# Step places from differences of the edge tables, and a new order of TensorE's products ahead of a graph kernel's counting loop

## The chip, the core and the metric

One core of a Trainium2 chip runs the whole program. The metric is the device time of one execution in microseconds (us); less is better. TensorE is PE in the profile, VectorE DVE, ScalarE ACT, GpSimd POOL, SyncE SP.

## What is computed

Two blocks of a graph network on 3125 nodes with 256 features and 50000 edges; `dst` is sorted and falls mostly on low node numbers.

```python
def _gcn_conv(x, src, dst, W, b, n):
    xw = x @ W
    deg = jax.ops.segment_sum(ones, dst, num_segments=n) + 1.0
    dinv = jax.lax.rsqrt(deg)
    msg = xw[src] * (dinv[src] * dinv[dst])[:, None]
    return jax.ops.segment_sum(msg, dst, num_segments=n) + (dinv * dinv)[:, None] * xw + b
# block 1: x = layernorm(x + conv(relu(conv(relu(conv(x, W1)), W2)), W3))
# block 2: h = x @ W_neigh; keep the 32 largest of each row; sum over edges, over the degree
#          x = layernorm(x + x @ W_self + neigh)
```

Both blocks use the same edges, so the kernel first turns the edge list into a dense matrix of edge counts, held in `AT`, and every aggregation is then a product with it.

## The kernel before

**The counting loop.** The targets are cut into 158 windows of 20 nodes (`WIN`, `NW`), the sorted edges into 391 groups of 128 (`GE`, `NG`). A step is one group seen from one window; there are `NSTEP` = 548 places for them. Each step is one TensorE product (L1230) of a one-hot of the source's place (`lohot`) with a one-hot of a key made of source tile and target (`keyhot`), summed in PSUM in one bank for each window. DVE writes the one-hots in `hots`: one `lohot` for each 8 steps (L849) and one `keyhot` for each step (L852), up to `RING` = 8 steps ahead of PE (`s_cnt`). ACT evacuates the windows in pairs, from the middle outwards, with a copy into `AT` (L667) and a clearing of the two banks (L672), which frees them (`s_free`). SP turns that into leave for the steps (`s_go`, L435 to L437). The first pair takes 5 steps, the second 6.

**What stands ahead of the loop.** The kernel must find for each step its group, its key and its source columns. That is done on all engines in one long chain with no DMA in it but the two edge lists:

- SP loads `dst`, ACT loads `src` into `ints`, each in three DMAs (`load_edges`, L399 to L405). They count up `s_dst` and `s_src`. Behind `dst` SP issues the weights, the biases and x.
- POOL makes constants (L547 to L574): `ident`, `iota_s`, `gidx`, `places`, a matrix `ahead`, `iota_key`, `iota_lo`, and the ones in `lohot`. `s_pc` counts three points in them.
- DVE makes small tables from them (L782 to L793), then the window of each group's last edge (L800, L801: `windows`), `away` and the four `evhot` (L803 to L807), and releases PE by `s_lasts` and `s_win`. It makes `wd16` and `dm` (L811, L813), `begun` from PE's sums (L816 to L819), `key16` and `lo16` (L823, L825), and for each half of the steps (`PIECES` = 2) from the path sums eight one-hots over groups `started` and `ended` (L837, L838) and their difference `grouphot` (L841).
- PE multiplies ones 40 times (`run_ahead`, L1142), finds the previous group's window (L1150, L1151), counts the window starts (L1136 to L1136, 12 small products, `s_cols`), multiplies ones 8 times, sums the path places (L1164, L1166) and windows (L1171), the rows of banks, gates and ends for the sequencers (L1176 to L1184, `s_rows`), and then takes the tables at each step: 24 products of 276 columns (L1193), 12 for each half, four (one for each 128 groups) for each of the three tables `q16` (window, key, source column).
- DVE turns the last into `stepkey` (L859, L860), ACT into `steplo` (L653) and the tables of the sequencers (L648 to L650, `s_tab`). PE waits for all of it, then opens the banks with 8 products of one column (L1202), and the loop begins.

Behind the loop come four passes of aggregation (L1256, L1266) with the dense layers between them, bound by TensorE. Everything ahead is serial with them, since they need `AT`.

All order here is written by hand: each engine runs its instructions in the order of the text and waits on counting semaphores.

## Time and profile before

| | us |
|---|---|
| median of 3 runs | 857.68 (857.44 to 859.85) |
| the profiled execution | 859.56 |
| its span | 857.7 |
| mean granted clock of TensorE | 0.982 of full |

The profile is a trace of one execution. Its page gives busy shares, the chain of work that ended last, and groups of instructions; further views give the chain of waits, the timeline of an engine and a table by stretches. Times are counted from the start of the span. A row of a timeline or of the chain of waits begins with the start and the length in us; a row with xN merges N instructions, and lengths of pipelined instructions overlap. The stretch that the change touches is the first 24 us; the loop runs from there to 209 us.

A granted clock of 1.00 is 2.4 GHz of TensorE, 0.50 is 1.2 GHz.

### The profile page before, as it was taken

The numbers are of one execution on the slowest core, as the hardware profiler recorded it, in microseconds if no ns is written. First come the engines' busy times: TensorE is split into PE (matmuls) and PEld (weight loads), VectorE is DVE, ScalarE is ACT, GpSimd is POOL, SyncE is SP. The second block draws the span as 40 slices with busy tenths as digits, with TensorE's granted clock in tenths as the row PEclk, the third lists the DMA queues.
The fourth block names the chain that finished last, engine by engine and source line by source line (L and its number), as shares of the span: only waits on it lengthen the run. The fifth ranks groups of instructions, "written<-read, shape, count | busy, mean of one in ns | idle before, by whom it ended". The sixth has DMA issues, their size and how long they took to land.

```text
span 857.7 us, 15728 instructions
## 1 busy us (share of the span) xinstructions
PE 802.1 (94%) x5203; PEld 559.7 (65%) x5203; DVE 456.1 (53%) x1450; ACT 217.6 (25%) x321; POOL 76.3 (9%) x134
## 2 busy tenths in 40 slices
PE   8877778888999999999999999999999999989996
PEld 4433344444554555546555446998989998989996
DVE  7999999999732112123121222267676876343222
ACT  2799999852300101010000000011111111000000
POOL 2000000002000000000000000123233222011000
PEclk6899999999999999999999999999999999999999
DMA  8000000001000000240100024103112252122110
GB/s 203 21 2 1 1 1 2 1 4 20 26 25 7 25 25 10 68 96 1 31 5 20 25 56 117 31 21 89 31 50 72 62 130 68 37 78 74 49 47 24
DMA packets 37693, 35.48 MB, mean 41 GB/s; under 512 B 3591, under 2 KB 37560, under 8 KB 37635
## 3 DMA queue, kind: packets, MB, share of 16 engines
q1 hardware_dynamic: 37221, 34.51, 15.6%
q8 instruction: 35, 0.57, 0.3%
q10 hardware_dynamic: 414, 0.20, 0.1%
q14 instruction: 23, 0.19, 0.1%
...
## 4 chain that ended last, share of the span: by engine, by line
PE 69%; DVE 25%; issue 3%; ACT 2%; POOL 1%; DVEq 0%; ACTq 0%; SPq 0%; POOLq 0%
PE P L1256 29%; PE P L1266 26%; DVE SX L852 14%; DVE lohot L849 4%; PE P L1322 4%; PE P L1377 3%; PE P L1305 2%; PE P L1230 1%; ACT AT L667 1%; DVE SX L1106 1%; DVE B L1100 1%; PE P L1193 1%; DVE SX L1035 1%; PE P L1365 1%; DVE stats L1042 1%
## 5 line engine op out<-in xcount | busy, mean ns | idle before, releaser
L1266 PE MATMUL P<-SX,AT 125*125 125x256 f16 x2500 | 278.4, 274 | 2.2 <-DVE SX L1035 2.2
L1266 PEld LDWEIGHTS P<-SX,AT 125*125 (+1 forms) x2500 | 275.3, 137 | 3.8 <-issue 2.4
L1256 PE MATMUL P<-AT,SX 125*128 (+2 forms) x1400 | 269.8, 352 | 0.3 <-DVE SX L902 0.3
L1256 PEld LDWEIGHTS P<-AT,SX 125*128 125x128 f16 x1400 | 127.6, 97 | 135.1 <-DVE SX L902 0.4
L1230 PE MATMUL P<-SX,lohot 128*128 128x500 f16 x548 | 148.8, 401 | 36.9 <-DVE SX L852 19.3
L852 DVE TENSOR_SCALAR SX<-SX 128x500 f16<-128x500 f16 x548 | 149.3, 349 | 1.3 <-PE P L1230 0.9
L1230 PEld LDWEIGHTS P<-SX,lohot 128*128 128x128 f16 x548 | 76.5, 145 | 108.5 <-issue 89.6
L967 DVE SCALAR_TENSOR_TENSOR SX<-P,tabs,SX 125x256 f16<-125x256 f32 (+1 forms) x50 | 20.9, 478 | 129.7 <-ACT SX L699 129.7
L667 ACT ACTIVATE AT<-P 128x1000 f16<-128x1000 f32 x79 | 78.2, 990 | 31.5 <-PE P L1230 31.5
L699 ACT ACTIVATE SX<-P,tabs 125x256 f16<-125x256 f32 (+1 forms) x50 | 19.8, 475 | 243.5 <-PE P L1322 243.5
L672 ACT ACTIVATE P<-zero 128x1000 f32<-128x1000 f32 x75 | 75.5, 1007 | 7.1 <-ACT AT L667 0.4
L1035 DVE SCALAR_TENSOR_TENSOR SX<-P,tabs,SX 125x256 f32<-125x256 f32 x50 | 21.7, 474 | 78.4 <-PE P L1266 74.1
L977 DVE TENSOR_SCALAR SX<-P 128x1000 f16<-128x1000 f32 (+1 forms) x14 | 15.2, 1089 | 68.5 <-PE P L1256 41.8
L849 DVE TENSOR_TENSOR lohot<-SX 128x1000 f16<-128x1000 f16 x69 | 46.8, 678 | 1.5 <-PE P L1230 1.3
...
L1100 DVE MAX8 B<-SX 125x8 f32<-125x256 f32 x100 | 37.6, 415 | 9.8 <-ACT SX L725 9.3
L1106 DVE MATCH_REPLACE8 SX<-B,SX 125x256 f32<-125x256 f32 x100 | 40.2, 409 | 0.2 <-issue 0.2
L1377 PE MATMUL P<-W,DG 128*125 128x512 f16 x150 | 34.6, 379 | 1.0 <-DVE DG L1076 1.0
L740 ACT ACTIVATE SX<-SX 125x256 f16<-125x256 f32 (+1 forms) x25 | 9.6, 417 | 86.4 <-DVE SX L1110 86.4
L986 DVE TENSOR_TENSOR SX<-P,SX 128x1000 f16<-128x1000 f32 (+1 forms) x7 | 7.6, 1087 | 43.7 <-ACT SX L690 43.7
L1029 DVE TENSOR_SCALAR SX<-SX,mv,rstd 125x256 f32<-125x256 f32 x50 | 18.9, 419 | 18.6 <-POOL rstd L591 18.6
L1377 PEld LDWEIGHTS P<-W,DG 128*125 128x125 f16 x150 | 20.0, 136 | 11.1 <-DVE DG L1076 1.2
(158 smaller groups left out, 386.6 us busy)
## 6 DMA issues: line engine op xcount, KB each, us to landing
...
```

The costliest lines, as they stand in the source:

```text
L667: act.activation(ATw[:, :, HW - 1 - j:HW + j + 1:2 * j + 1, :].rearrange("p t b c -> p b t c"), P[:, b:b + 2, 0:KEYS].rearrange("p b (t c) ...
L672: act.activation(P[:, b:b + 2, 0:KEYS], zero32[:, :].unsqueeze(2).broadcast_to([128, 2, KEYS]), ACT.Copy).then_inc(s_free, 2)
L849: dve.tensor_tensor(lohot[:, s // LOS % LORING, 0:TR, :], iota_lo, steplo[:, s:s + LOS].unsqueeze(1).broadcast_to([128, TR, LOS]), ALU.is_ ...
L852: dve.tensor_scalar(keyhot[:, s % RING, :], iota_key, stepkey[:, s:s + 1], None, ALU.is_equal).then_inc(s_hots, 1)
L1035: last = dve.scalar_tensor_tensor(ring_tile(k, j), P[0:TR, bank + j // 2, (j % 2) * D:(j % 2 + 1) * D], scale[:, bass.ds(t0 + j, 1)], ring ...
L1100: dve.max(top8[0:TR, v, r, :], row).then_inc(s_topk, 1)
L1106: dve.match_replace(neigh_left[v], top8[0:TR, v, r, :], row, GONE).then_inc(s_topk, 1)
L1230: pe.matmul(Pf[:, bass.ds(bank[s % LOADS], KEYS)], lohot[:, s // LOS % LORING, :, s % LOS], keyhot[:, s % RING, :], start=False, stop=True ...
L1256: last = pe.matmul(P[:, 2 * (k % 2) + h, 0:nt * TR], lhs, rhs, start=first and u == 0 and a == 0, stop=final and u == n - 1 and a == 1)
L1266: last = pe.matmul(P[0:TR, bank + j // 2, (j % 2) * D:(j % 2 + 1) * D], lhs, rhs, start=first and u == 0 and a == 0 and j % 2 == 0, stop=f ...
L1322: last = pe.matmul(P[0:TR, 6 + j // 2, (j % 2) * D:(j % 2 + 1) * D], hT[:, a, kt, j * TR:(j + 1) * TR], w, start=kt == 0 and (a, b) == PRO ...
L1377: last = pe.matmul(P[0:TR, 6 + slot2(k, j), :], x1T[:, slot2(k, j), a, h, :], W4p[h][b], start=h == 0 and (a, b) == PRODUCTS[0], stop=h == ...
```

## The change

The place of a step in the tables is no longer picked by a one-hot over groups. Each table is replaced by its differences from group to group, and a step's value is the sum of the differences of all groups that have started. So `ended` and `grouphot` are gone, and `started` alone is the right side of the 24 products. The differences come from TensorE: for each of the three tables two products with a matrix `less16` (1 on the diagonal, -1 beside it; one of 512 columns, one of 384 that joins the blocks of 128 groups), which ACT copies to `q16` from PSUM.

Beside that: `iota_lo` is now made by ACT and `iota_key` by DVE, both from `iota_s`, which POOL makes first; POOL's other constants come in a new order, `ident` behind the matrix. `wd16` is made by ACT. `dst`'s last DMA goes to ACT's queue ahead of those of `src`. PE's order is new: the ends row stands ahead of the path sums, the difference products stand between the sums, the other rows between the two halves of the 24 products. The 40 products on ones are 30, and the 8 are 14 and stand behind the 24 products. PSUM banks are dealt anew.

```diff
-AHEAD = (40, 8)
+AHEAD = (30, 14)
...
-    KB, LB, WB, CB, HB2 = (4, 7), (5, 0), (6, 1), (0, 1), (6, 7)
-    ROW, COL = ((2, 96), (3, 0)), 480
-    ENDS, GATES, PREV = (2, 0), (3, 280), (5, 0)
+    KB, LB, WB, CB, HB2 = (5, 7), (1, 0), (4, 6), (0, 1), (6, 0)
+    QB = (5, 7, 4)
+    ROW, COL = ((2, 96), (3, 0)), (1, 500)
+    ENDS, GATES, PREV = (2, 0), (3, 280), (0, 500)
...
-            load_edges(sp, 1, dst, s_dst)
+            load_full(sp, 1, dst, s_dst)
+            sp.wait_ge(s_dc, 1)
+            load_left(sp, 1, dst, s_dst)
...
+            pool.iota(iota_s, pattern=[[1, NS]], base=0, channel_multiplier=0,
+                      allow_small_or_imprecise_dtypes=True).then_inc(s_pc, 1)
+            pool.iota(gidx, pattern=[[128, GK]], base=0, channel_multiplier=1, allow_small_or_imprecise_dtypes=True)
+            for c, (base, up) in enumerate(((1, 2), (-1, -2), (0, 2))):
+                last = pool.iota(places[:, c:c + 1], pattern=[[1, 1]], base=base, channel_multiplier=up,
+                                 allow_small_or_imprecise_dtypes=True)
+            link(last)
+            pool.memset(places[0:1, 1:2], HW - 1.0).then_inc(s_pc, 1)
...
+            link(pool.memset(less[:, :, :], 0.0))
+            link(pool.affine_select(out=less[:, 0, :], in_=less[:, 0, :], compare_op=ALU.not_equal, fill=-1.0,
+                                    base=1, pattern=[[-1, 128]], channel_multiplier=1))
+            pool.affine_select(out=less[:, 0, :], in_=less[:, 0, :], compare_op=ALU.not_equal, fill=1.0,
+                               base=0, pattern=[[-1, 128]], channel_multiplier=1)
+            pool.affine_select(out=less[:, 1, :], in_=less[:, 1, :], compare_op=ALU.not_equal, fill=-1.0,
+                               base=-127, pattern=[[-1, 128]], channel_multiplier=1).then_inc(s_pc, 1)
             link(pool.memset(ident[:, :], 0.0))
...
-            link(pool.iota(iota_key, pattern=[[1, KEYS]], base=1, channel_multiplier=0,
-                           allow_small_or_imprecise_dtypes=True))
...
-            load_edges(act, 0, src, s_src)
+            act.wait_ge(s_dc, 1)
+            load_last(act, 1, dst, s_dst)
+            load_full(act, 0, src, s_src)
+            load_left(act, 0, src, s_src)
+            load_last(act, 0, src, s_src)
+            act.wait_ge(s_pc, 1)
+            act.activation(iota_lo, iota_s[:, 0:TR].unsqueeze(2).broadcast_to([128, TR, LOS]), ACT.Copy
+                           ).then_inc(s_ilo, 1)
+            act.wait_ge(s_dst, 16 * 3)
+            act.activation(edge16[:, 2, :], ints[:, 1, :], ACT.Copy, bias=WHOLE - (WIN - 1) / (2.0 * WIN),
+                           scale=1.0 / WIN).then_inc(s_wd, 1)
...
+            def copy_differences(n, q):
+                act.wait_ge(s_diff, n)
+                act.activation(q16[:, q, :, :].rearrange("p k e -> p (k e)"), P[:, QB[q], 0:GX], ACT.Copy
+                               ).then_inc(s_q16, 1)
+            def copy_lo(p):
+                act.wait_ge(s_places, p + 1)
+                act.activation(steplo[:, p * PS:(p + 1) * PS], P[:, LB[p], 0:PS], ACT.Copy).then_inc(s_tlo, 1)
+            copy_differences(1, 2)
             for p in range(PIECES):
                 act.wait_ge(s_path, p + 1)
                 act.activation(path16[:, p * PS:(p + 1) * PS], P[:, CB[p], 0:PS], ACT.Copy).then_inc(s_p16, 1)
+            copy_differences(2, 0)
             for p in range(PIECES):
                 act.wait_ge(s_path, PIECES + p + 1)
                 act.activation(win16[:, p * PS:(p + 1) * PS], P[:, HB2[p], 0:PS], ACT.Copy).then_inc(s_w16, 1)
+            copy_differences(3, 1)
+            copy_lo(0)
             act.wait_ge(s_rows, 1)
             for p, (b, c) in enumerate(ROW):
                 act.activation(bank_at[0:1, p * PS:(p + 1) * PS], P[0:1, b, c:c + PS], ACT.Copy)
             act.activation(gate_at[0:1, :], P[0:1, GATES[0], GATES[1]:GATES[1] + NGATE], ACT.Copy)
             act.activation(ends_at[0:1, :], P[0:1, ENDS[0], ENDS[1]:ENDS[1] + HW], ACT.Copy).then_inc(s_tab, 1)
-            for p in range(PIECES):
-                act.wait_ge(s_places, p + 1)
-                act.activation(steplo[:, p * PS:(p + 1) * PS], P[:, LB[p], 0:PS], ACT.Copy).then_inc(s_tlo, 1)
+            copy_lo(1)
...
+            dve.tensor_scalar(iota_key, iota_s[:, 0:KEYS], 1.0, None, ALU.add)
+            dve.wait_ge(s_pc, 2)
...
+            dve.wait_ge(s_pc, 3)
+            dve.tensor_copy(less16[:, :, :], less).then_inc(s_less, 1)
...
-            link(dve.tensor_scalar(wd16, dsti, 1.0 / WIN, WHOLE - (WIN - 1) / (2.0 * WIN), ALU.mult, ALU.add))
-            dve.tensor_tensor(gend, windows, gidx, ALU.add)
-            link(dve.scalar_tensor_tensor(dm, wd16, -float(WIN), dsti, ALU.mult, ALU.add))
+            link(dve.tensor_tensor(gend, windows, gidx, ALU.add))
+            dve.wait_ge(s_prev, 1)
+            b, c = PREV
+            link(dve.scalar_tensor_tensor(gprev, gend, -1.0, P[:, b, c:c + GK], ALU.add, ALU.subtract))
+            dve.wait_ge(s_wd, 1)
+            dve.scalar_tensor_tensor(dm, edge16[:, 2, :], -float(WIN), ints[:, 1, :], ALU.mult, ALU.add)
...
-            dve.scalar_tensor_tensor(key16, hi16, float(WIN), dm, ALU.mult, ALU.add)
+            dve.scalar_tensor_tensor(edge16[:, 0, :], hi16, float(WIN), dm, ALU.mult, ALU.add).then_inc(s_edge16, 1)
             dve.wait_ge(s_lows, 1)
-            dve.tensor_tensor(lo16, lows, srci, ALU.add)
-            dve.wait_ge(s_prev, 1)
-            b, c = PREV
-            link(dve.scalar_tensor_tensor(gprev, P[:, b, c:c + GK], -1.0, gidx, ALU.add, ALU.add))
+            dve.tensor_tensor(edge16[:, 1, :], lows, ints[:, 0, :], ALU.add).then_inc(s_edge16, 1)
...
-                    dve.tensor_scalar(ended[:, k, piece(p)], path16[:, piece(p)], gend[:, k:k + 1], None, ALU.is_gt)
                     last = dve.tensor_scalar(started[:, k, piece(p)], path16[:, piece(p)], gprev[:, k:k + 1], None,
                                              ALU.is_gt)
-                link(last)
-                dve.tensor_tensor(grouphot[:, :, piece(p)], started[:, :, piece(p)], ended[:, :, piece(p)],
-                                  ALU.subtract).then_inc(s_hot, 1)
+                last.then_inc(s_hot, 1)
...
-            run_ahead(AHEAD[0])
+            def differences(q):
+                pe.matmul(P[:, QB[q], 0:GX], less16[:, 0, :], edge16[:, q, :], start=True, stop=False)
+                pe.matmul(P[:, QB[q], GE:GX], less16[:, 1, :], edge16[:, q, 0:GX - GE],
+                          start=False, stop=True).then_inc(s_diff, 1)
+            run_ahead(AHEAD[0], 3)
+            pe.wait_ge(s_pc, 3)
             pe.wait_ge(s_lasts, 1)
-            pe.wait_ge(s_pc, 2)
             b, c = PREV
-            pe.matmul(P[:, b, c:c + GK], ahead[:, 0, :], last2[:, 1:GK + 1], start=True, stop=False)
...
-            run_ahead(AHEAD[1])
+            b, c = ENDS
+            ended_in(P[0:1, b, c:c + HW], lambda n, k: one16[0:n, 0:1], lambda n, k: evhot[0:n, k, 2:NW + 1:2], False)
+            pe.matmul(P[0:1, b, c:c + HW], one16[0:1, 0:1], iota_s[0:1, 2:NW + 1:2], start=False, stop=True
+                      )
+            pe.wait_ge(s_less, 1)
+            pe.wait_ge(s_wd, 1)
+            differences(2)
             pe.wait_ge(s_begun, 1)
             for p in range(PIECES):
                 pe.matmul(P[:, CB[p], 0:PS], one16[0:1, :], iota_s[0:1, p * PS:(p + 1) * PS], start=True, stop=False)
@@ -1166,33 +1218,44 @@
                     last = pe.matmul(P[:, CB[p], 0:PS], jumps[:, q:q + 1].broadcast_to([HW, 128]),
                                      begun[:, q, p * PS:(p + 1) * PS], start=False, stop=q == 1)
                 last.then_inc(s_path, 1)
+            pe.wait_ge(s_edge16, 1)
+            differences(0)
             for p in range(PIECES):
+                if p == 1:
+                    pe.wait_ge(s_p16, 1)
                 for q in range(2):
                     last = pe.matmul(P[:, HB2[p], 0:PS], hops16[:, q:q + 1].broadcast_to([HW, 128]),
                                      begun[:, q, p * PS:(p + 1) * PS], start=q == 0, stop=q == 1)
                 last.then_inc(s_path, 1)
+            pe.wait_ge(s_edge16, 2)
+            differences(1)
+            def places_of(p):
+                pe.wait_ge(s_hot, p + 1)
+                for n, (q, b) in enumerate(((2, WB), (0, KB), (1, LB))):
+                    pe.wait_ge(s_q16, n + 1)
+                    if p == 1 and n == 0:
+                        pe.wait_ge(s_w16, PIECES)
+                    for k in range(GK):
+                        n = GL if k == GK - 1 else 128
+                        last = pe.matmul(P[:, b[p], 0:PS], q16[0:n, q, k, :], started[0:n, k, p * PS:(p + 1) * PS],
+                                         start=k == 0, stop=k == GK - 1)
+                last.then_inc(s_places, 1)
+            places_of(0)
             for p, (b, c) in enumerate(ROW):
                 for q in range(2):
                     pe.matmul(P[0:1, b, c:c + PS], banks16[:, q:q + 1], begun[:, q, p * PS:(p + 1) * PS],
                               start=q == 0, stop=q == 1)
             b, c = GATES
             for q in range(2):
-                pe.matmul(P[0:1, b, c:c + NGATE], one16[0:HW, 0:1], begun[:, q, GATE - 1:NS:GATE],
-                          start=q == 0, stop=q == 1)
-            b, c = ENDS
-            ended_in(P[0:1, b, c:c + HW], lambda n, k: one16[0:n, 0:1], lambda n, k: evhot[0:n, k, 2:NW + 1:2], False)
-            pe.matmul(P[0:1, b, c:c + HW], one16[0:1, 0:1], iota_s[0:1, 2:NW + 1:2], start=False, stop=True
-                      ).then_inc(s_rows, 1)
-            for p in range(PIECES):
-                pe.wait_ge(s_hot, p + 1)
-                pe.wait_ge(s_w16, PIECES)
-                for q, b in ((2, WB), (0, KB), (1, LB)):
-                    for k in range(GK):
-                        n = GL if k == GK - 1 else 128
-                        last = pe.matmul(P[:, b[p], 0:PS], q16[0:n, q, k, :], grouphot[0:n, k, p * PS:(p + 1) * PS],
-                                         start=k == 0, stop=k == GK - 1)
-                last.then_inc(s_places, 1)
+                last = pe.matmul(P[0:1, b, c:c + NGATE], one16[0:HW, 0:1], begun[:, q, GATE - 1:NS:GATE],
+                                 start=q == 0, stop=q == 1)
+            last.then_inc(s_rows, 1)
+            places_of(1)
+            pe.wait_ge(s_tlo, 1)
+            run_ahead(AHEAD[1], LB[0])
```

On PE, in the kernel before, the stretch from the second group of products on ones to the opening of the banks:

```order
L1142 MATMUL P<-one 128x128 x8
L1164 MATMUL P<-AT,one 128x276
L1166 MATMUL P<-AT 128x276 x2
L1164 MATMUL P<-AT,one 128x276
L1166 MATMUL P<-AT 128x276 x2
L1171 MATMUL P<-AT 128x276 x4
L1176 MATMUL P<-AT 1x276 x4
L1180 MATMUL P<-AT,one 1x138 x2
L1136 MATMUL P<-AT,one 1x79 x4
L1184 MATMUL P<-AT,one 1x79
L1193 MATMUL P<-AT 128x276 x24
L1202 MATMUL P<-AT 128x1 x8
```

In the changed kernel the same stretch of PE, from behind the path sums (the ends row, L1174 and L1208, and the first difference pair stand ahead of those):

```order
L1186 MATMUL P<-AT 128x512
L1187 MATMUL P<-AT 128x384
L1227 MATMUL P<-AT 128x276 x4
L1186 MATMUL P<-AT 128x512
L1187 MATMUL P<-AT 128x384
L1242 MATMUL P<-AT 128x276 x12
L1249 MATMUL P<-AT 1x276 x4
L1253 MATMUL P<-AT,one 1x138 x2
L1242 MATMUL P<-AT 128x276 x12
L1180 MATMUL P<-one 128x128 x14
L1265 MATMUL P<-AT 128x1 x8
```

Two difference pairs have come in between the sums and the 24 products, the 24 are in two halves with the rows between them, and the products on ones have moved from ahead of the sums to just ahead of the last wait.

On POOL, the constants of the kernel before:

```order
L547 MEMSET ident 128x128
L548 ISA
L548 AFFINE_SELECT ident<-ident 128x128
L551 IOTA AT 128x552
L553 IOTA AT 128x4
L556 IOTA AT 79x1 x3
L559 MEMSET AT 1x1
L561 MEMSET AT 128x256
L563 AFFINE_SELECT AT<-AT 128x128 x2
L567 IOTA SX 128x500
L569 IOTA SX 128x1000
L572 MEMSET lohot 128x2x24
```

and of the changed kernel:

```order
L565 IOTA AT 128x552
L567 IOTA AT 128x4
L569 IOTA AT 79x1 x3
L573 MEMSET AT 1x1
L574 MEMSET AT 128x256
L575 AFFINE_SELECT AT<-AT 128x128
L577 AFFINE_SELECT AT<-AT 128x128
L579 AFFINE_SELECT AT<-AT 128x128
L581 MEMSET ident 128x128
L582 AFFINE_SELECT ident<-ident 128x128
L584 MEMSET lohot 128x2x24
```

The two large iotas of 500 and 1000 columns have left POOL, and `ident` has moved from the front to behind the matrix.

## Rows read from the trace of the kernel before

**Rows 1.** the page: shares of the chain that ended last

```profile
PE 69%; DVE 25%; issue 3%; ACT 2%; POOL 1%; DVEq 0%; ACTq 0%; SPq 0%; POOLq 0%
```

**Rows 2.** chain of waits ahead of the loop: start us, us, what

```profile
5.35 1.82 DVE AT L803
...
14.60 0.35 PE P L1136 x4
...
15.02 6.89 PE P L1193 x24
...
21.93 0.46 DVE AT L859
...
22.96 0.37 PE P L1202 x8
...
23.81 3.98 PE P L1230 x9
```

**Rows 3.** timeline of POOL: start us, length us, instruction, [idle before <-releaser]

```profile
1.63 0.63 POOL L551 IOTA AT<- 128x552 f16 x1 [0.17 <-POOL ident L548]
...
4.62 0.56 POOL L567 IOTA SX<- 128x500 f16 x1 [0.17 <-POOL AT L563]
5.24 1.89 POOL L569 IOTA SX<- 128x1000 f16 x1
```

**Rows 4.** timeline of DVE ahead of the loop, columns as before

```profile
3.30 0.20 DVE L782 TENSOR_SCALAR AT<-AT 128x160 f16<-128x160 f16 x1 [1.53 <-POOLq L560]
...
4.53 0.17 DVE L800 TENSOR_SCALAR AT<-AT 128x4 f32<-128x4 int32 x1
4.73 0.47 DVE L801 TENSOR_SCALAR AT<-AT 128x4 f32<-128x4 f32 x1
5.35 1.81 DVE L803 TENSOR_SCALAR AT<-AT 128x4 f32<-128x4 f32 x1
7.20 0.17 DVE L804 TENSOR_SCALAR AT<-AT 128x4 f16<-128x4 f32 x1
```

**Rows 5.** timeline of PE ahead of the loop

```profile
9.41 1.04 PE L1142 MATMUL P<-one 128*128 128x128 f16 x8
10.55 0.41 PE L1164 MATMUL P<-AT,one 1*128 1x276 f16 x1
...
14.95 6.95 PE L1193 MATMUL P<-AT 128*128 128x276 f16 x24
```

**Rows 6.** timeline of ACT, its source load and the loop's first evacuations

```profile
1.98 0.24 ACTq L405 DMA_DIRECT2D AT<-in_src  x1
...
5.83 0.63 ACT L636 ACTIVATE AT<-AT 128x512 f16<-128x512 int32 x1 [2.30 <-DMA AT<-in_src]
...
26.14 1.00 ACT L667 ACTIVATE AT<-P 128x1000 f16<-128x1000 f32 x1 [3.81 <-PE P L1230]
...
28.64 1.00 ACT L667 ACTIVATE AT<-P 128x1000 f16<-128x1000 f32 x1 [0.39 <-PE P L1230]
```

**Rows 7.** stretches of PE: us, busy (x), PEclk, DMA share, GB/s

```profile
6.00:8.20 2.20, 0.00 (x0) 1.00 0.62 194
...
14.90:21.80 6.90, 6.90 (x26) 0.50 1.13 230
...
23.80:28.70 4.90, 4.89 (x12) 0.50 0.04 12
...
80.00:83.30 3.30, 3.30 (x10) 0.50 0.00 0
...
762.70:766.00 3.30, 3.30 (x18) 0.50 0.41 94
```

**Rows 8.** timeline of DVE in the loop: first, last wait for a bank

```profile
57.64 0.68 DVE L849 TENSOR_TENSOR lohot<-SX 128x1000 f16<-128x1000 f16 x1 [0.40 <-PE P L1230]
...
60.31 0.68 DVE L849 TENSOR_TENSOR lohot<-SX 128x1000 f16<-128x1000 f16 x1
...
79.86 1.35 DVE L852 TENSOR_SCALAR SX<-SX 128x500 f16<-128x500 f16 x4 [0.30 <-PE P L1230]
```

91 lines of the change are left out of this document (41 added, 50 removed).

## The prediction

> **What bounds the kernel now.** I read the page's chain first, then the chain of waits of the first 24 us, then each engine's timeline there, then the loop. The page's chain gives TensorE 69% and DVE 25% [rows 1]: the four passes behind the loop are PE's, the loop is DVE's one-hots, and all of it is serial. The change touches only what is ahead of the loop, so at most 24 of 857.7 us are at stake, and the question is by how much the loop's first evacuations come earlier.
>
> Ahead of the loop the chain stays on DVE up to the window counts. There two DVE instructions on 128x4 numbers stand out: L801 took 0.47 us and L803 1.81 us, where L804, of the same size, took 0.17 [rows 4]. L801 ended at 5.20, just behind POOL's iota L567 (4.62 to 5.18), L803 at 7.16, just behind the iota L569 (5.24 to 7.13) [rows 3]. DVE was held up by them. From 10.55 PE never rests until 21.9 (15.02 + 6.89): path sums, windows, rows, and then the 24 products, 6.89 us or 0.287 each [rows 2, 5]. Behind them come 1.06 us of DVE's keys (21.9 to 22.96), the opening products and 0.85 us until the loop's first step at 23.81 [rows 2].
>
> TensorE's granted clock is the other thing to see. It was full, though PE was idle, from 6 to 8.2, and half through the 24 products and through the loop's first 4.9 us [rows 7]. In the loop that means 0.44 us a step (nine steps in 3.98) [rows 2]. ACT's second evacuation waited for PE: it began at 28.64, which is the 11th step, 23.81 + 11 x 0.44 [rows 6]. From there ACT runs without a gap, a pair in 2.02 us (two passes of 1.0), and DVE is stopped for want of banks from 57.64 to 79.86 [rows 8], six times, 1.8 us in all. So the end of the loop hangs on when that second evacuation starts, not on DVE's own pace, as long as DVE loses less than that 1.8 us.
>
> **The change part by part.**
>
> POOL's two iotas leave. L801 and L803 fall to the 0.17 of L804: 0.30 + 1.64 = 1.94 us off the path [rows 4]. The Trainium skill, page "SBUF — State Buffer", section "SBUF: two separate sides", calls it a lock on a port pair that DVE's faster forms and GpSimd share, held for a whole instruction; the two ends above agree to 0.03 us. By the same rule DVE's new `iota_key` would wait beside POOL's small iotas, 0.14 us each; the sum below does not rest on that.
>
> POOL's other constants: `places` let DVE begin at 3.30 [rows 4]; `ident` in front of them took from 0.7 to 1.63, where `iota_s` began [rows 3], so DVE's constants can start 0.9 us earlier. But DVE now first makes `iota_key`, and waits for the matrix, which has one more select, and copies it. I take 0.3 us earlier at `windows`; bounds 0 and 0.6 (DVE's constants take 1.2 us, from 3.30 to `windows` at 4.53 [rows 4], and POOL's longer matrix ends at best some 0.6 before that).
>
> `wd16` moves to ACT behind the table load and `iota_lo`. ACT's passes over 512 and 1000 elements are 0.63 and 1.0 us [rows 6]; both end near 5.9, before DVE wants it (about 6). `dm` (0.7) then lies in the time in which PE counts window starts. Cost nothing; 0.3 if ACT is late.
>
> So `begun`, which lets PE go at 10.55 [rows 5], comes 1.94 + 0.3 = 2.25 us earlier, at 8.3 (bounds 7.8 and 8.8).
>
> PE from there. It spent 21.91 - 10.55 = 11.36 us. The ends row, 0.35 and a product of under 0.1, goes ahead of the sums into PE's wait: -0.42 [rows 2]. The first difference pair lies there too. The other two pairs are on the path: 896 columns each. By the loop's products (0.44 for 500 columns) a pair is 0.79, by the 24 products (0.287 for 276) 0.93; I take 0.83, as these are long ones: +1.66, bounds 1.58 and 1.86. Sum 12.6, so the last of the 24 ends at 20.9, which is 1.0 us earlier than 21.9. This takes half clock all through. DVE's work between falls (8 one-hots in place of 16 and two subtractions) but it was not on the path. ACT's three new copies of 512 columns, near 0.6 each, fall between PE's products: the last is wanted 2.3 us (8 products) into the first twelve.
>
> The products on ones: 14 behind the 24. Eight took 1.04 us at half clock, their tail in it [rows 5], so 0.11 to 0.13 each: 1.5 to 1.8. DVE's last keys want 1.06 us. At half clock the ones are not a filling, they end 0.5 us behind the keys and push the opening products: +0.5, bounds 0 (at full clock they take half) and 0.75.
>
> The loop thus starts 1.0 - 0.5 = 0.5 us earlier, near 23.3, and with bounds of the parts put together 0 to 1.3 earlier. With the loop's clock as before the second evacuation moves by the same amount; to that comes about 0.2 for window counts and ends at full clock, since the clock was full until 8.2 [rows 7] and this work now falls before that. **0.7 us.**
>
> The source list: it is issued behind `s_dc` and a DMA of `dst` on ACT's queue, its last DMA about 0.75 us later than 1.98 [rows 6]. It had landed at 5.8. PE wants the key differences near 10, and ACT's 0.63, DVE's 0.7 and waits are between, so a landing up to 8.2 costs nothing. That cover is 2.4 us.
>
> **The rivals.**
>
> A. *The clock is full when the loop starts.* The ones are dense and stand right ahead of it; before, PE had idled 1 us there. For it: the clock rose in the loop after 4.9 us of dense products of 128 rows [rows 7], and products on ones are as dense. Against: 6.9 us of the 24 products without a gap did not raise it [rows 7]. Its worth: the first 11 steps cost 4.83 us now. At full clock five steps take some 1.3 us, ACT starts 0.13 behind them (26.14 now, five steps end at 26.01 [rows 6]), and the second evacuation follows 2.02 behind the first: 3.5 us, 1.35 less. With the 0.7: 2.05; if the ones also stop overrunning, 2.5. Time 855.4. The Trainium skill, page "TensorE: Matmul & The Clock Gate", section "Part 1: The HAM clock gate (the "warmup" mystery)", says that the default is the throttled state, that activity lifts it, and that the moment differs from run to run. By that rule one execution may get it and another not; rows 7 agree with a rise behind dense work only.
>
> B. *The clock rises already within the 24 products.* Then each takes about 0.14 in place of 0.287, twelve of them 1.7 us less, on top of A: 4.2 us, 853.5. Against it stands the same row; only the second pair of differences is new there.
>
> C. *Slower.* Further half-clock stretches fall due. In this trace the clock was at half from 80 to 83.3, behind the bank waits, and from 762.7 to 766 [rows 7]. In the first a step takes 0.44 us in place of DVE's 0.33 (eight in 57.64 to 60.31 [rows 8]): up to 0.8 us. In the second PE was bound, and half of 3.4 is 1.7. The profiled execution is 1.9 above the median, a little less than what these two make. An execution of the changed kernel may meet both where the median of before met none: +2.5 - 0.7 = 1.8, 859.5. It decides where a PE wait of 1 to 2 us meets the clock's decision; the earlier loop shifts all these waits. The same sign has a source list that lands behind 9.0, each us further costing one; for that nothing speaks but the later issue.
>
> D. *Nothing moves*, as the loop start is held by something that I have not seen, say the sequencers' tables: their rows end behind the first twelve products, near 17.5, and ACT takes 1 us for them, long before the loop. 857.7.
>
> **How the numbers follow.** The sum against the profiled execution's own time: 859.56 - 0.7 = 858.9. Against the median of the runs, which is 1.88 lower, 857.0; I predict the median. Chances: the forecast with its bounds (0 to 1.3) 0.46, A 0.27, B 0.06, C 0.13, D 0.08. Its own range is 856.4 to 857.7, and the two half-clock stretches can be met in part by any median. The range goes down through A's 2.5 and a little beyond, to 854.7, leaving out B and a part of A, and up to 858.8, in which most of C lies. A measurement of this kernel can tell 0.3% from no change, 2.6 us: faster means below 855.1. That takes B and the better half of A, and some of what the median's own scatter adds: 0.24. Slower by that, above 860.3, is the far end of C: 0.05. The rest, 0.71, is within it. Most likely, then, a small gain that a comparison can barely see.
>
> **What would show it.** DVE's L838 and L840 (the old L801, L803) at 0.2 us each; if L840 takes over 0.4, something else of POOL held DVE. `begun` released near 8.3. A difference pair at 0.8 us. The last of L1242 near 20.9. The 14 ones ending behind DVE's L897, about 0.5 us; ahead of it, the clock was up. The loop's first step near 23.3, the second L703 at 28.0; if at 26.5, A. ACT's evacuations without a gap behind it, DVE's bank waits still between 57 and 80, and everything behind the loop as it was. I am wrong if PE waits between `begun` and the last of the 24, most of all at the differences, or if the time moved behind the loop.

## The result, and the profile after

The changed kernel took 851.81 us (median of 5 executions, 851.12 to 854.01), against 859.41 (857.44 to 859.9) for the kernel before on the same chip: a ratio of 0.9926, with a 95% interval of 0.9913 to 0.994. A repeat of the unchanged pair gave 0.9915 (0.9898 to 0.9932). So it is faster by 0.7 to 0.9%, 7 to 7.6 us, where the prediction said 0.7 us and a range that ended at 854.7. The forecast of 857.0 was taken from a median of 857.68; from this comparison's 859.41 the same 0.7 us would have given 858.7. The profiled execution took 851.3, span 849.0; before, 859.56 and 857.7.

The page's shares of the chain, as in [rows 1]:

```profile
PE 68%; DVE 23%; issue 4%; ACT 3%; POOL 1%; DVEq 0%; ACTq 0%; SPq 0%; POOLq 0%
```

DVE's timeline ahead of the loop, against [rows 4], with the last keys at its end (start us, length us, instruction, idle before it):

```profile
4.01 0.17 DVE L838 TENSOR_SCALAR AT<-AT 128x4 f32<-128x4 f32 x1
4.33 0.17 DVE L840 TENSOR_SCALAR AT<-AT 128x4 f32<-128x4 f32 x1
...
16.91 0.45 DVE L897 SCALAR_TENSOR_TENSOR SX<-P,AT 128x276 f32<-128x276 f32 x1
```

The two held-up instructions, 0.47 and 1.81 us long, are 0.17 each. The last keys end at 17.36.

PE's timeline, against [rows 5]:

```profile
1.62 3.38 PE L1180 MATMUL P<-one 128*128 128x128 f16 x30 [1.62 <-DVE AT L811]
...
7.62 0.29 PE L1216 MATMUL P<-AT,one 1*128 1x276 f16 x1
...
8.65 0.38 PE L1186 MATMUL P<-AT 128*128 128x512 f16 x1
8.87 0.35 PE L1187 MATMUL P<-AT 128*128 128x384 f16 x1
9.03 1.10 PE L1227 MATMUL P<-AT 79*128 79x276 f16 x4
9.92 0.63 PE L1186 MATMUL P<-AT 128*128 128x512 f16 x1
10.35 0.53 PE L1187 MATMUL P<-AT 128*128 128x384 f16 x1
10.67 2.87 PE L1242 MATMUL P<-AT 128*128 128x276 f16 x12
...
14.29 2.10 PE L1242 MATMUL P<-AT 128*128 128x276 f16 x12
16.32 0.96 PE L1180 MATMUL P<-one 128*128 128x128 f16 x14
17.46 0.34 PE L1265 MATMUL P<-AT 128*128 128x1 f16 x8 [0.18 <-issue]
18.27 4.01 PE L1293 MATMUL P<-SX,lohot 128*128 128x500 f16 x16 [0.48 <-SPq L455]
```

The path sums start at 7.62 (10.55 before). A pair of difference products takes 0.57 us at 8.65 and 0.96 at 9.92, the ends of pipelined products included; from its start to that of the product behind it, it is 0.38 and 0.75. The second twelve take 2.10 us, 0.175 each, where a product took 0.287. The 14 ones end at 17.28, ahead of the last keys at 17.36. The stretches with their granted clock, against [rows 7] (us, busy (x), PEclk, DMA share, GB/s):

```profile
5.70:9.00 3.30, 3.15 (x28) 1.00 0.76 229
9.10:12.40 3.30, 3.30 (x14) 0.50 1.11 259
12.50:14.30 1.80, 1.80 (x13) 1.00 1.14 232
...
80.00:83.30 3.30, 2.72 (x12) 1.00 0.00 0
762.70:766.00 3.30, 3.30 (x33) 1.00 0.56 171
```

By the trace's clock records TensorE was at its full 2.4 GHz level from 5.62 to 9.03, at half until 12.45, and at full from there to 845.3. Before, it was at half from 8.27 to 28.76 and again for 3.4 us at 80 and at 763. ACT's timeline, against [rows 6]:

```profile
7.02 0.63 ACT L658 ACTIVATE AT<-AT 128x512 f16<-128x512 int32 x1 [1.17 <-DMA AT<-in_src]
...
21.76 0.99 ACT L703 ACTIVATE AT<-P 128x1000 f16<-128x1000 f32 x1
```

The second evacuation begins at 21.76, 6.88 us earlier than the 28.64 of before. The lead stays near 6.9 us to the end of the loop; PE's first aggregation product behind it started at 211.02 before:

```profile
204.04 0.37 PE L1319 MATMUL P<-AT,SX 125*128 125x500 f16 x1 [0.25 <-DVE SX L940]
```

That is 6.98 earlier. The last 1.7 us of the span's 8.7 are in the passes behind, where the half-clock stretch at 763 is absent. PE's last group of those passes (from the end of the 150 products of 128x512 to its own end) took 125.7 us before and 124.0 after.

### The profile page after: what moved, and what is told of

Read it like the earlier page. It is cut to its first block, busy times and chain, and to the rows that moved or that the text cites. A ratio compares the mean times of both kernels' runs of the same rounds, so it can differ in the third digit from the quotient of the medians.

```text
span 849.0 us, 15726 instructions
## 1 busy us (share of the span) xinstructions
PE 795.6 (94%) x5205; PEld 556.9 (66%) x5205; DVE 450.9 (53%) x1441; ACT 220.3 (26%) x326; POOL 73.8 (9%) x133
## 4 chain that ended last, share of the span: by engine, by line
PE 68%; DVE 23%; issue 4%; ACT 3%; POOL 1%; DVEq 0%; ACTq 0%; SPq 0%; POOLq 0%
PE P L1319 30%; PE P L1329 27%; DVE SX L888 13%; PE P L1385 4%; DVE lohot L885 4%; PE P L1440 3%; ACT AT L703 2%; PE P L1368 2%; DVE SX L1144 1%; DVE B L1138 1%; DVE SX L1073 1%; PE P L1428 1%; DVE stats L1080 1%; PE P L1242 1%; PE P L1180 1%
## 5 line engine op out<-in xcount | busy, mean ns | idle before, releaser
L1293 PE MATMUL P<-SX,lohot 128*128 128x500 f16 x548 | 146.5, 393 | 37.8 <-DVE SX L888 21.5
```

The costliest lines, as they stand in the source:

```text
L1293: pe.matmul(Pf[:, bass.ds(bank[s % LOADS], KEYS)], lohot[:, s // LOS % LORING, :, s % LOS], keyhot[:, s % RING, :], start=False, stop=True ...
```

## The experiments

Each variant was compared with the kernel before on the same chip; its ratio is against that, with a 95% interval. A trace is of one execution, the median is over all of them. The products on ones are called ones for short, and a loop start is the start of the loop's first product.

The theory after seeing this trace had three parts. **(P)** POOL's iotas had held DVE. **(Q)** In the new order PE's products of 128 output columns follow one another without a stretch of thin rows, and this raises its clock inside the 24 products. **(R)** The ones in the last wait keep it up. Rivals: chance alone, the ones alone, the operands' content, the wide pairs alone.

### Is it chance, and is it the operands

`after_again`: the changed kernel unchanged. 

> The changed kernel unaltered, as the comparison of this set. Theory D: most executions raise the clock within the 24 products, median 5 to 8 us below the kernel before. Its rival L (luck: the five runs of the first comparison happened on a good moment of the clock) would show a median of 854 or more and a spread of over 5 us, like that of the two kernels without some of the products on ones.

Measured: 852.37 (851.05 to 852.76, 4 executions), ratio 0.9915 (0.9898 to 0.9932). Clock full from 12.42, loop start 18.31. Chance alone is out for the gain of this kernel.

`a_sparse`:

```diff
-                                             ALU.is_gt)
+                                             ALU.is_equal)
```

This makes `started`, the right side of the 24 products, nearly all zeros in place of about half ones. It leaves out the sum over all groups that have started, so the step places and the output are wrong; the amount of work is the same.

> The kernel after, with one comparison of VectorE changed: the place table that the difference products read holds a one only where a start equals the slot, so that it is nearly all zeros in place of about half ones (the output is then not the reference's, since step places are wrong; the amount of work is the same). Rival to be told apart, that it is what the operands hold that raised TensorE's clock in the change, not how closely the products follow: the clock would then stay at half through both difference pairs and the 24 products, and the time would be 3 us or more above after's. Theory of the dense row: the clock is full from 12.4 or 12.5 on as in after, and the loop starts within 0.3 us of 18.3. The time itself can differ in the loop, since other steps are looked up in the tables: only the stretch ahead of the loop decides.

Measured: 851.99 (851.19 to 854.56, 4 executions), ratio 0.993 (0.9902 to 0.9957). In its trace the first full stretch was missing, so the loop started at 19.92 and not within 0.3 us of 18.3. But the clock rose at 14.09, within the first twelve, and the second twelve took 2.10 us as after. So what `started` holds doesn't decide; what the pairs of difference products hold wasn't varied here, but in `b_order_pairs` below they read other operands and the clock rose too.

### POOL's iotas

`b_iotas`: the kernel before, with the change's two replacements of the iotas:

```diff
-            link(pool.iota(iota_key, pattern=[[1, KEYS]], base=1, channel_multiplier=0,
...
-            link(pool.iota(iota_lo, pattern=[[1, TR], [0, LOS]], base=0, channel_multiplier=0,
...
+            act.activation(iota_lo, iota_s[:, 0:TR].unsqueeze(2).broadcast_to([128, TR, LOS]), ACT.Copy
...
+            dve.tensor_scalar(iota_key, iota_s[:, 0:KEYS], 1.0, None, ALU.add)
```

> The kernel before with one part of the change alone: POOL no longer makes iota_key and iota_lo; DVE and ACT make them from iota_s as in the changed kernel. Theory P (DVE's L801 and L803 were held up by those two iotas): both fall to 0.17 us, the path sums start 1.9 us earlier (near 8.6) and, the 24 products still at half clock, the second evacuation comes near 26.7: 1.9 us faster than before. If the clock follows the time of the start alone (rival S), more than 4 us faster, with the 24 products at 0.14 each. If the iotas were not the cause, L803 stays above 1 us and nothing moves.

Measured: 857.19 (856.28 to 858.89, 10 executions), ratio 0.9984 (0.9973 to 0.9994), 1.7 us below 858.93. DVE, then PE:

```profile
5.10 0.17 DVE L802 TENSOR_SCALAR AT<-AT 128x4 f32<-128x4 f32 x1
5.42 0.17 DVE L804 TENSOR_SCALAR AT<-AT 128x4 f32<-128x4 f32 x1
```

```profile
8.79 0.41 PE L1166 MATMUL P<-AT,one 1*128 1x276 f16 x1 [0.30 <-DVE AT L820]
...
13.20 6.94 PE L1195 MATMUL P<-AT 128*128 128x276 f16 x24
```

The two instructions take 0.17 us each, the path sums start 1.76 us earlier, and the 24 stay at 0.289. (P) holds, and by itself leaves the 24 at half clock.

`a_iotas`: the change with both iotas back on POOL. 

> The changed kernel with the two iotas put back on POOL, behind the difference matrix. Theory P: DVE's small instructions that fall beside them (L838 to L844) take up to 2 us more, the path sums start near 9.5, and the clock still rises within the 24 products: 1.5 to 2.2 us slower than the changed kernel. Rival S (the early start gives the clock): the 24 products run at half clock and it is 5 us or more slower.

Measured: 855.52 (854.5 to 859.89, 10 executions), ratio 0.9972 (0.9953 to 0.999). Path sums at 10.08, clock full from 14.58, second twelve in 2.10 us, loop start 21.21, 2.9 us later than after the change. The median is 3.7 above 851.81, more than the 1.5 to 2.2 expected, and the path sums came later than the 9.5 expected. DVE shows the same hold, now on L837, which ran beside the larger iota (3.88 to 5.77) and had taken 0.29:

```profile
3.88 1.92 DVE L837 TENSOR_SCALAR AT<-AT 128x4 f32<-128x4 int32 x1
```

Of the 2.46 us that the path sums lost, 1.98 are between this trace and `head0_again`, which also counts the windows at half clock (8.10); the rest is the early full stretch, which here ended at 7.76.

### The products on ones

`a_tail0`: `AHEAD = (30, 0)`. 

> The changed kernel without the 14 products on ones ahead of the opening of the banks; nothing else differs. Theory D (density): the clock rises within the 24 products because dense products of 128 rows now stand there without a thin one between, long before those ones; they lie in PE's wait for the keys (16.3 to 17.4). Then taking them away changes the time by less than 0.5 us, the granted clock still rises near 12.5 and the loop's second evacuation stays near 21.8. Rival O (the ones do it): the loop starts at half clock, the second evacuation comes 1.3 us later, near 23.1, and the whole is 1.3 us or more slower than the changed kernel.

Measured: 857.18 (853.52 to 860.5, 9 executions), ratio 0.9973 (0.9954 to 0.9992). PE's timeline, and its stretches:

```profile
17.61 0.34 PE L1265 MATMUL P<-AT 128*128 128x1 f16 x8 [1.22 <-DVE SX L897]
18.40 7.00 PE L1293 MATMUL P<-SX,lohot 128*128 128x500 f16 x24 [0.46 <-SPq L455]
```

```profile
19.10:22.40 3.30, 3.30 (x9) 0.50 1.05 219
...
759.80:763.10 3.30, 3.30 (x18) 0.50 0.49 105
```

The loop starts only 0.13 later, but the clock falls at 19.06, behind the 1.22 us wait, and the second evacuation is at 22.67, 0.9 later. More stretches at half follow, at 73.7, 595.9 and 759.8. The one at 760 costs 1.7. The one at 596 lies in a part that took 163.6 us here and 160.5 after the change (from the first to the last of the 150 products of 128x512). But not all of these 3.1 us are the clock's. Ahead of that stretch, still at full clock, PE waited 2.37 us for DVE (0.82 after the change). DVE was late because POOL got a part of x from its DMA 1.6 us later, counted from the first of those 150 products. In `head0_again`, below, the same wait stands without any half-clock stretch there, and the part took 1.4 us more:

```profile
594.88 0.74 PE L1428 MATMUL P<-ident,SX 125*128 125x125 f32 x4 [2.33 <-DVE SX L1067]
```

So 1.4 of the 3.1 are the later landing, whose cause no run shows, and 1.7 the stretch. (R) holds for this trace. The median is 5.4 above 851.81, where the theory allowed 0.5. The rival's "1.3 us or more" covers it, but by stretches that it did not name: of the 5.7 us by which this trace's span is longer, 0.9 are there at the second evacuation and 4.8 come near 596 and 760.

`a_head0`: `AHEAD = (0, 14)`. 

> The changed kernel without the 30 products on ones at the start. Theory D: the count of window starts (L1174, L1201) and the path sums now run at half clock; that is on the path by some 0.3 to 0.8 us, and the rise within the 24 products comes as before or one stretch later: 0.3 to 2 us slower than the changed kernel. Rival H (it is the early full clock that carries over): no rise until the loop, 5 us or more slower, second evacuation near 28.

Measured: 856.2 (854.17 to 861.06, 10 executions), ratio 0.997 (0.9954 to 0.9987). The profiled one was the slowest, 861.06, although its second evacuation came 1.85 us earlier than before; it too has such a wait and such a stretch, between 596 and 602:

```profile
8.12 0.41 PE L1216 MATMUL P<-AT,one 1*128 1x276 f16 x1
...
12.22 3.53 PE L1242 MATMUL P<-AT 128*128 128x276 f16 x12
...
16.93 3.51 PE L1242 MATMUL P<-AT 128*128 128x276 f16 x12
20.37 1.67 PE L1180 MATMUL P<-one 128*128 128x128 f16 x14
...
22.41 1.05 PE L1293 MATMUL P<-SX,lohot 128*128 128x500 f16 x2 [0.17 <-SPq L455]
```

The clock rose only at 25.44. Up to the loop this execution is the one that the prediction's sum described. `head0_again` is a second trace of the same kernel. 

> The kernel after without its first 30 products on ones, a second look at the same kernel. In the look before this one the clock stayed at half until 25.4 us, though the dense row from the path sums on was as it is after the change, and that execution was the slowest of ten (861.06; the others 854.17 to 860.69). Theory, that such a row raises the clock in some executions and misses it in others by when it begins: an execution of 854 to 857 shows full clock from within the 24 products on, and 858 or above shows none. Rival, that without the first products on ones the clock never rises there: half clock until 25 in this one too, whatever its time.

Measured: 855.92, and the clock rose at 13.93:

```profile
8.10 0.41 PE L1216 MATMUL P<-AT,one 1*128 1x276 f16 x1
...
12.20 2.85 PE L1242 MATMUL P<-AT 128*128 128x276 f16 x12
...
15.80 2.10 PE L1242 MATMUL P<-AT 128*128 128x276 f16 x12
```

Path sums 0.02 us apart in the two, and one execution has the rise, the other not. The second evacuation came at 26.79 and 23.29: this is the clock's worth in one and the same kernel, 3.5 us. The first ones aren't needed for a rise, and without them it can be missed; whether it can be missed with them too isn't known. `a_more`: `AHEAD = (36, 17)`. 

> The kernel after with 36 products on ones ahead of its path sums in place of 30 and 17 in its last wait in place of 14, a candidate for a better version. Theory: the first 30 end with little to spare, so six more (0.054 us each at full clock, 0.11 at half) put the path sums 0.2 to 0.5 us later, while three more in the last wait add at most 0.15 us behind the second half's keys: loop start 0 to 0.6 us later, time within 1 us of after's. It is faster than after only if after's own clock falls late in some executions: then its spread of 3 us gets narrower.

Measured: 853.25 (851.75 to 854.5, 4 executions), ratio 0.9938 (0.9914 to 0.9962): not better than 30 and 14. The rise came at 14.49, loop start 20.37, 2.1 later than after the change where 0 to 0.6 was expected; the early full stretch was missing.

`b_ones`: the kernel before, with 32 ones directly ahead of its 24 products:

```diff
+            for _ in range(32):
+                pe.matmul(P[:, 4, 0:128], one16[:, :], one16[:, :], start=True, stop=True)
```

> The kernel before with 32 more products on ones directly ahead of its 24 products; they cost 3.4 us at half clock, all on the path. Theory V (the full clock through the 24 products and the loop's first steps is worth 3.4 + 1.3 us, and dense products raise it): the 24 products take 3.4 to 4 us in place of 6.9, and the second evacuation comes between 27 and 29; the time is 0 to 1.5 us below the kernel before, despite 3.4 us of useless work. Rival W (the clock would not rise there, or would be of no worth): 3.4 us slower than before.

Measured: 860.38 (857.42 to 861.02, 10 executions), ratio 1.0005 (0.9993 to 1.0017).

```profile
15.17 3.59 PE L1188 MATMUL P<-one 128*128 128x128 f16 x32
18.56 4.51 PE L1195 MATMUL P<-AT 128*128 128x276 f16 x24
```

The clock rose at 19.41 and fell at 26.24, behind the last wait (1.75 us here, unfilled). The 24 take 4.51 us in place of 6.95; the 3.59 us for the ones eat that. The second evacuation at 29.91 and the time missed theory V (27 to 29, and 0 to 1.5 below), but dense ones did raise the clock, which its rival denied.

### The order and the wide pairs

In these kernels the step places are still picked by `grouphot`, and the 40 and 8 ones of the kernel before stay. `dummy()` is one pair of products of the differences' width (512 and 384 columns) whose result nobody reads.

`b_pairs`, the kernel before with two pairs, one ahead of the window sums and one ahead of the 24:

```diff
+            dummy()
             for p in range(PIECES):
                 for q in range(2):
                     last = pe.matmul(P[:, HB2[p], 0:PS], hops16[:, q:q + 1].broadcast_to([HW, 128]),
...
+            dummy()
             for p in range(PIECES):
                 pe.wait_ge(s_hot, p + 1)
```

> The kernel before with two useless pairs of products of 512 and 384 columns, on weights of ones, one between the path sums and the window sums and one directly ahead of the 24 products, as the difference pairs stand in the changed kernel; grouphot and all else stay. They cost 1.6 us at half clock. Theory D: they raise the clock within the 24 products in many executions, so the time is 0 to 3 us below the kernel before. Rival E (the early start or the started operand did it, not the pairs): 1.6 us slower than before, with the 24 products at 0.287 each.

Measured: 860.52 (858.69 to 863.04, 10 executions), ratio 1.0013 (1.0 to 1.0026). Half clock from 9.1 to 29.58; the 24 took 6.97 us. Pairs alone only cost in this trace, and the median is 1.2 above.

`b_order`, with places in two halves and the rows between them:

```diff
+            places_of(0)
             for p, (b, c) in enumerate(ROW):
...
-            for p in range(PIECES):
+            places_of(1)
```

> The kernel before with one thing of the change alone: the order of TensorE's work. The twelve products of the first half of the slots come directly behind the window sums, then the rows, gates and bank ends, then the twelve of the second half; ScalarE copies the first half's bank column ahead of its two copies of a table. Still without difference pairs and without the 44 products on ones. Theory, that TensorE's clock rises where dense products of 128 columns and more follow one another without a stretch of one-row products or waits: the run of such products is as long as path sums, window sums and twelve products, some 7 us from 10.5 to 17.5 and without the pairs; the clock may rise there (then the last of the second twelve ends 2 to 3 us earlier than 21.9 and the time is 2 to 4 us below before's) or only later. Rival, that the order is worth nothing by itself: last product of the second half within 0.5 us of 21.9, time within 1 us of before's.

Measured: 860.4 (858.58 to 861.5, 10 executions), ratio 1.0018 (1.0007 to 1.0029), slower.

```profile
14.61 3.50 PE L1182 MATMUL P<-AT 128*128 128x276 f16 x12 [1.24 <-DVE AT L842]
...
24.27 0.35 PE L1207 MATMUL P<-AT 128*128 128x1 f16 x8 [1.07 <-DVE SX L861]
```

The rows had covered DVE's group tables. In the new order PE waits 1.24 us for them, and the clock rises only at 28.03. `b_order_pairs` adds the two pairs, one between the sums as above and one in that wait:

```diff
+            dummy()
             places_of(0)
```

> As b_order, with two pairs of products more whose results nobody reads, of the width of the change's difference pairs, one between path sums and window sums and one directly ahead of the first twelve: the row of dense products is then what it is after the change, while the step table is still folded from sums and the 44 products on ones are absent. The two pairs do 1.66 us of useless work at half clock. Theory of the unbroken dense row: clock up by the middle of the first twelve, second twelve at under 0.2 us each in place of 0.29, loop start at or ahead of 24.0, 0 to 3 us below before's time, though what holds the clock in the last wait is missing. Rival, that only the products on ones raise it: half clock through both twelves, loop start near 26, and 1 to 2 us above before's time.

Measured: 859.09 (857.35 to 860.65, 10 executions), ratio 1.0002 (0.999 to 1.0014).

```profile
14.61 2.54 PE L1189 MATMUL P<-AT 128*128 128x276 f16 x12
...
18.16 2.10 PE L1189 MATMUL P<-AT 128*128 128x276 f16 x12
21.33 0.34 PE L1215 MATMUL P<-AT 128*128 128x1 f16 x8 [1.07 <-DVE SX L861]
22.14 7.32 PE L1243 MATMUL P<-SX,lohot 128*128 128x500 f16 x24 [0.47 <-SPq L437]
```

The first twelve start at the same 14.61 as in `b_order`, the clock rises at 15.64, and the loop starts 2.95 us earlier. It falls again at 22.46, behind the unfilled wait of 1.07 us. This trace is of the fastest of ten executions; how many of the others had the rise isn't known, and the median gained 1.3 us over `b_order`.

`c_fill`: `b_order` with twelve ones in the 1.24 us wait.

```diff
+            for _ in range(12):
+                pe.matmul(P[:, 4, 0:128], one16[:, :], one16[:, :], start=True, stop=True)
             places_of(0)
```

> The kernel before in the new order of TensorE's work, as b_order, with one thing more: twelve products on ones (128 columns each, 1.3 us at half clock) in the place where b_order let TensorE wait 1.24 us for VectorE's group tables, between the window sums and the first twelve products. No pairs of products of the differences' width. Theory that a wait, or a stretch of one-row products, breaks the row that raises the clock: with the wait filled the row is unbroken from the eight products on ones at 9.4, the clock rises near 15 to 16 as with the two pairs of b_order_pairs, the loop starts near 22.5 and the time is 0 to 1.5 us below b_order's 860.4. Rival, that it is the wide pairs (512 and 384 columns) that do it: no rise ahead of the loop, loop start near 25, time as b_order's or up to 0.3 above.

Measured: 859.26 (857.18 to 862.48, 10 executions), ratio 1.0003 (0.9988 to 1.0018). Both twelves took 3.50 us, the clock rose at 30.67; but PE had also idled 0.53 us ahead of its path sums. `c_fill_again`, a second trace: 

> c_fill unchanged, a second look. In the first look (859.14) the clock stayed at half until 30.67, and TensorE had also idled 0.53 us ahead of its path sums; of its ten executions four lay at 857.2 to 857.6, where b_order (same order, wait unfilled) had none below 858.58. Theory, that a filled wait lets the clock rise in some executions: one at or below 857.7 shows full clock from within the first twelve products on and a loop start near 22.5. Rival, that only the wide pairs can do it: half clock through all 24 products in this one too.

Measured: 860.31, no idle from 9.42 on and still half clock:

```profile
13.15 1.49 PE L1187 MATMUL P<-one 128*128 128x128 f16 x12
14.60 3.51 PE L1182 MATMUL P<-AT 128*128 128x276 f16 x12
...
19.69 3.50 PE L1182 MATMUL P<-AT 128*128 128x276 f16 x12
```

So (Q) as first put, that a row without gaps is enough, is not borne out. Neither trace fell among the executions at or below 857.7 for which the expectation named a rise, and four of the ten of `c_fill` did.

`b_pairs_close`: the old order, both pairs within the row of sums; against `b_pairs`:

```diff
+            dummy()
             for p, (b, c) in enumerate(ROW):
...
-            dummy()
             for p in range(PIECES):
                 pe.wait_ge(s_hot, p + 1)
```

> b_pairs, with the second of the two dummy pairs directly behind the window sums in place of behind the rows: both pairs stand inside one row of products of 128 columns, 0.9 us apart, in the old order with the rows, gates and bank ends (2.2 us of one-column-wide products) behind them and then the 24. Theory, that the two wide pairs close together in the row of sums raise the clock, whatever follows: up near 15 to 16 in most executions, so that the 24 take 4 to 5.5 us in place of 6.95 and the last of them ends at 21 to 22, loop start 23 to 24, time 857.5 to 859.5, at or below before's. Rival, that it takes the first twelve directly behind them too (the new order): half clock through the 24 as in b_pairs, loop start at 25.1, time 860 to 861.

Measured: 859.29 (856.59 to 863.03, 10 executions), ratio 1.0003 (0.9986 to 1.002). In its trace (860.65) no rise ahead of the loop, loop start 25.08:

```profile
16.26 6.95 PE L1201 MATMUL P<-AT 128*128 128x276 f16 x24
```

`a_rows`: the change with the first twelve moved behind the rows.

```diff
-            places_of(0)
             for p, (b, c) in enumerate(ROW):
...
+            places_of(0)
             places_of(1)
```

> The changed kernel with the bank and gate rows (six products that give one row each) put back between the difference pairs and the first twelve of the 24 products, so that the dense stretch is broken as in the kernel before. The work is the same. Theory D: the clock rises later or in fewer executions, 1 to 4 us slower in the median than the changed kernel. Rival N (the rows count like any other product): within 0.5 us of it.

Measured: 856.33 (854.79 to 857.86, 5 executions), ratio 0.9966 (0.9952 to 0.9981). Here the clock rose, at 12.98, just as the rows ran, and the 24 took 4.14 us; the loop starts 2.0 us later than after the change. It was expected to rise later, or in fewer executions. It also loses the cover for DVE's first keys (PE waits 0.97 us ahead of the bank opening) and lacked the early full stretch (path sums at 8.20), so its time doesn't price the order alone.

### Put together again

`c_tail`: `b_order_pairs` with 14 ones in the last wait.

```diff
             places_of(1)
+            pe.wait_ge(s_tlo, 1)
+            for _ in range(14):
+                pe.matmul(P[:, LB[0], 0:128], one16[:, :], one16[:, :], start=True, stop=True)
```

> b_order_pairs, with fourteen products on ones in TensorE's last wait (behind the second twelve, while VectorE makes its last keys), as in the change. Theory: they fill a wait of 1.07 us that stood ahead of the bank opening in b_order_pairs, at full clock they are 0.75 us and hidden, and the half-clock stretch from 22.46 to 25.88 in the loop's first steps goes: second evacuation 0.5 to 1.3 us earlier behind the loop start (4.27 in b_order_pairs, 3.49 after the change), time 0.5 to 1.5 us below 859.1. Rival, that a fall follows the dense row whatever is in the wait: the stretch stays, and the time is 859.1 or above.

Measured: 857.89 (855.17 to 862.4, 10 executions), ratio 0.9996 (0.9974 to 1.0018). Clock full from 15.67 to 77.11 without a fall; loop start 22.37, second evacuation at 25.83, 3.46 behind it (4.27 in `b_order_pairs`). Again (R). The wide spread leaves open what it is worth in the median.

`c_all`: `c_tail` with the edit of `b_iotas`. 

> c_tail, with the two large iotas off GpSimd as well: all of the change but its difference method itself; the step table is still folded from TensorE's sums by VectorE's comparisons, and the two pairs of products stand in for the difference products, so that TensorE does the same work. Theory that the gain is iotas, order, filled waits and clock, and nothing of it the smaller fold: loop start at 20 to 20.5 (1.8 below c_tail's), time 853 to 856, most of the way from 859.1 to after's 852. Rival, that the fewer one-hots of VectorE in the difference method carry a part of their own: time above 856.5.

Measured: 854.44 (854.18 to 855.12, 4 executions), ratio 0.9944 (0.9928 to 0.9961).

```profile
8.79 0.41 PE L1173 MATMUL P<-AT,one 1*128 1x276 f16 x1 [0.36 <-DVE AT L821]
...
12.93 2.89 PE L1191 MATMUL P<-AT 128*128 128x276 f16 x12
...
16.84 2.10 PE L1191 MATMUL P<-AT 128*128 128x276 f16 x12
...
20.81 4.02 PE L1248 MATMUL P<-SX,lohot 128*128 128x500 f16 x16 [0.47 <-SPq L438]
```

Of some 7 us, 4.7 come without any difference being used: iotas, order, filled waits, and two pairs of useless products that only keep TensorE at work.

The loop still starts 2.5 us later than after the change. Later path sums make 1.17 of it (8.79 against 7.62), the ends row between the twelves 0.27, and the way from the path sums to the first twelve 1.09: 4.14 us here, all at half clock, and 3.05 after the change, which ran at full to 9.03. There DVE's smaller work counts too. Here the first half of `grouphot` is ready only 3.99 us behind the start of the path sums (at 12.78), and DVE alone works on it for 2.47 us, so with it the first twelve could not have followed in 3.05. This is worked out from the trace; no run tries it:

```profile
12.04 0.74 DVE L843 TENSOR_TENSOR AT<-AT 128x1104 f16<-128x1104 f16 x1
```

### All traces side by side

All times in us. "Rise" is where the full clock that reaches the loop, or its first steps, begins.

| kernel | path sums | rise | loop start | 2nd evacuation | median |
|---|---|---|---|---|---|
| before | 10.55 | 28.76 | 23.81 | 28.64 | 858.9 to 859.4 |
| `b_iotas` | 8.79 | 24.94 | 22.02 | 26.40 | 857.19 |
| `b_pairs` | 10.37 | 29.58 | 25.09 | 29.84 | 860.52 |
| `b_pairs_close` | 10.36 | 29.75 | 25.08 | 29.92 | 859.29 |
| `b_order` | 10.56 | 28.03 | 25.09 | 29.47 | 860.4 |
| `c_fill_again` | 10.55 | 28.52 | 25.07 | 29.45 | 859.26 (`c_fill`) |
| `b_ones` | 10.77 | 19.41 | 25.64 | 29.91 | 860.38 |
| `b_order_pairs` | 10.46 | 15.64 | 22.14 | 26.41 | 859.09 |
| `c_tail` | 10.79 | 15.67 | 22.37 | 25.83 | 857.89 |
| `c_all` | 8.79 | 14.77 | 20.81 | 24.32 | 854.44 |
| `a_head0` | 8.12 | 25.44 | 22.41 | 26.79 | 856.2 |
| `head0_again` | 8.10 | 13.93 | 19.82 | 23.29 | the same kernel |
| after | 7.62 | 12.45 | 18.27 | 21.76 | 851.81 |

The times are of one trace each, the medians of all executions. New order and both wide pairs: a rise ahead of the second twelve in ten of eleven traces (also in `after_again`, `a_sparse`, `a_more`, `a_iotas`, `a_tail0`). Without one of the two, and without 32 ones directly ahead: none in seven (before, `b_iotas`, `b_pairs`, `b_pairs_close`, `b_order`, `c_fill` twice). `a_rows`, which has the pairs but the rows ahead of the 24, rose too, so it isn't the order as such. Since one and the same kernel showed both (`a_head0`, `head0_again`), one trace without a rise doesn't show that a kernel can't have it. What exactly tips the clock stays open.

## Why the prediction was wrong

**The step that failed** is "This takes half clock all through", in the sum of PE's work from the path sums to the last of the 24. It priced that stretch at 12.6 us. It took 8.77 (7.62 to 16.39), because the clock was full in two parts of it. The rest of the sum came close: in the trace of `a_head0`, where the clock stayed at half, the stretch was 8.12 to 20.44, 12.3 us, the ones ended at 22.04, 0.64 behind the keys (0.5 forecast), and the loop started at 22.41, 0.9 earlier than the forecast 23.3 (0.2 from the path sums, 0.3 from this stretch, 0.4 behind it). A difference pair was put at 0.83 and is 0.75 on the path. Of the 6.88 us at the second evacuation, `a_head0` has 1.85; it differs from the changed kernel only in its first 30 ones and in the clock, so the other 5.03 are the clock's. At full clock a product of the 24 took 0.175, where rival B had 0.14.

**Iotas.** 1.94 forecast. The two instructions lost just that, and the path sums of `b_iotas` came 1.76 earlier, since DVE now makes `iota_key` ahead of them. The Trainium skill, page "SBUF — State Buffer", section "SBUF: two separate sides", describes an exclusive hold of a shared port pair for a whole GpSimd instruction; the trace agrees, since the two DVE instructions fell from 0.47 and 1.81 to 0.17 each when the iotas left.

**Path sums** at 8.3 forecast (7.8 to 8.8). At half clock they came at 8.12 and 8.10, inside, but by two misses that partly cancel. `windows` began 0.85 us earlier, at 3.68, where 0.3 was forecast and 0.6 the bound. And PE had no wait left for the ends row and the first pair: DVE's `begun` was ready at 7.76, and PE came 0.36 later. After the change they start at 7.62, because the full clock from 5.62 to 9.03 also hastened the window counts, the ends row and the first pair: 0.5 where I had put 0.2.

**Ones.** +0.5 forecast at half clock; at full clock they take 0.96 and are hidden, as rival A said. A fall behind the last wait, as in `a_tail0`, is what they prevent.

**Rival A** (0.27) worked out the second evacuation at 3.5 behind the loop start, measured 3.49 against 4.83: 1.34 for its 1.35. **Rival B** (0.06) is what happened: the clock rose within the 24. Its price of 1.7 was for half of them; on top of the forecast 0.7 come 3.8 for PE's stretch, 0.5 for path sums earlier still, 0.5 for the ones and 1.34 for the first steps: 6.8 in all, and 6.88 was measured at the second evacuation. "Against it stands the same row; only the second pair of differences is new there" named the part of the change that goes with the rise in these traces and gave it 6 in 100. It was wrong to take the 24 without a gap in [rows 7] as proof for a row of other work: of the added products I counted the columns, and never asked what they do to the clock of the products behind them.

**Rival C** went the other way. I saw only that more half-clock stretches could come. The profiled execution of after has neither of the two of before: the one at 763 was worth its 1.7 us, the one at 80 at most 0.1 (6.88 earlier ahead of it, 6.98 at the loop's end), where I had put up to 0.8. But in `a_tail0` and `a_head0` there were such stretches, one of them new, at 596 to 602, and these kernels' times spread over 7 us where after's spread over 3.

**Elsewhere**: the source list landed at 7.0, inside the 2.4 us of cover, and the bank waits lie between 60 and 77. **D** is out.
